# A coupling network's first-layer products issued between the other token group's layers, and its last half done by pairs of chunks

### What does this kernel compute?

```python
global_context = x.mean(axis=1, keepdims=True)
gf = _global_net(global_context, ...)           # 128 -> 64 -> 32 -> 1, gelu, gelu, sigmoid
out = x
for _ in range(3):
    tf = _coupling_net(out, ...)                # 128 -> 128 -> 64 -> 32 -> 1, three gelus, sigmoid
    combined = 0.7 * gf + 0.3 * tf
    coupling = 0.1 + adaptive_range * (combined - 0.5) * 2.0
    out = out + coupling * _twist(out)          # [o_r, o_i, p_r, p_i] -> [p_r, -p_i, -o_r, o_i]
return out
```

### What was edited?

Five things change, all in the coupling.

- Group 1's first two first-layer products are issued in the attention's end, behind group 0's third and fourth.
- The rest of the beginning is written out as `opening`: the third of these products stands between layers 3 and 4 of half (0, 0), the fourth behind layer 4. ScalarE's gelus are placed to match.
- `half(g, y, other, next_y)` now begins with layer 2. It issues the four turns of the other group and that group's next four first-layer products among its layers, so a half's own products have been issued in the half before. ScalarE's order follows.
- The last half, `closing`, does layers 3 and 4, the tanh, the factors and the products for each pair of chunks by itself. VectorE adds the last two quarters of the group to the residual, GpSimd the first two.
- SyncE stores group 1 as four quarters of 256 KB in place of two halves of 512 KB, GpSimd's two quarters first.

```diff
@@ -2331,6 +2331,8 @@
         if c == 0:
             pe.wait_ge(self.attended, self.exponentials)
         self.layer1_product(pe, 0, 0, c)
+        if c >= 2:
+            self.layer1_product(pe, 1, 0, c - 2)
...
+        def layer3_of_pair(g, p):
+            pe.wait_ge(g2_done[g], LAST * 2 + p + 1)
+            pe.matmul(bank(g, 2 + p)[0:64, :], w["cw3"][:], g2[g][:, p, :], start=True,
+                      stop=True).then_inc(l3_mm[g], 1)
+
+        def layer4_of_pair(g, p):
+            pe.wait_ge(g3_done[g], LAST + p + 1)
+            for t in range(TPC):
+                ins = pe.matmul(bank(1 - g, p)[:, t * 2:t * 2 + 2], g3_pair[p][:, t * P:t * P + P],
+                                w["cw4"][0:64, 0:2], start=True, stop=True)
+            ins.then_inc(l4_mm[g], 1)
...
-        def half(g, y, other, other_y):
-
-            if (g, y) != (0, 0):
-                layer1(g, y)
-            turning = 0 <= other_y < LAST
-            for c in range(GC):
-                if turning:
-                    turn(other, other_y, c)
-                if (g, y) == (0, 0) and c < 3:
-                    net_product(c)
-                if c < 2:
-                    layer2(g, y, c)
-                elif c == 2:
-                    layer3(g, y)
-                else:
-                    layer4(g, y)
-
+        def opening():
+
+            for p in range(2):
+                net_product(p)
+                layer2(0, 0, p)
+            net_product(2)
+            layer3(0, 0)
+            pe.wait_ge(net.net_act, 3)
+            net.layer1_product(pe, 1, 0, 2)
+            layer4(0, 0)
+            pe.wait_ge(attention.x_added, 1 + BATCH)
+            net.layer1_product(pe, 1, 0, 3)
+
+        def half(g, y, other, next_y):
+
+            layer2(g, y, 0)
+            layer2(g, y, 1)
+            turn(other, next_y - 1, 0)
+            turn(other, next_y - 1, 1)
+            layer3(g, y)
+            net.layer1_product(pe, other, next_y, 0)
+            turn(other, next_y - 1, 2)
+            layer4(g, y)
+            net.layer1_product(pe, other, next_y, 1)
+            turn(other, next_y - 1, 3)
+            net.layer1_product(pe, other, next_y, 2)
+            net.layer1_product(pe, other, next_y, 3)
+
+        def closing():
+
+            layer2(1, LAST, 0)
+            layer2(1, LAST, 1)
+            for p in range(2):
+                layer3_of_pair(1, p)
+            for p in range(2):
+                layer4_of_pair(1, p)
+
+        opening()
         for y in range(CYCLES):
-            half(0, y, 1, y - 1)
-            half(1, y, 0, y)
+            if y:
+                half(0, y, 1, y)
+            if y < LAST:
+                half(1, y, 0, y + 1)
+        closing()
...
+        def opening():
+            for p in range(2):
+                net_activation(p)
+                layer2(0, 0, p)
+            net_activation(2)
+            net.layer1_gelu(act, 1, 0, 0)
+            layer3(0, 0)
+            net.layer1_gelu(act, 1, 0, 1)
+            net.layer1_gelu(act, 1, 0, 2)
+            tanh(0, 0)
+            net.layer1_gelu(act, 1, 0, 3)
+
+        def half(g, y, other, next_y):
+            layer2(g, y, 0)
+            layer2(g, y, 1)
+            copy_back(other, next_y - 1, 0)
+            copy_back(other, next_y - 1, 1)
+            layer3(g, y)
+            net.layer1_gelu(act, other, next_y, 0)
+            copy_back(other, next_y - 1, 2)
+            tanh(g, y)
+            net.layer1_gelu(act, other, next_y, 1)
+            copy_back(other, next_y - 1, 3)
+            net.layer1_gelu(act, other, next_y, 2)
+            net.layer1_gelu(act, other, next_y, 3)
+
+        def layer3_of_pair(g, p):
+            act.wait_ge(l3_mm[g], LAST + p + 1)
+            act.activation(g3_pair[p], bank(g, 2 + p)[0:64, :], ACT.Gelu,
+                           bias=w["cb3"][0:64, 0:1]).then_inc(g3_done[g], 1)
+
+        def tanh_of_pair(g, p):
+            act.wait_ge(l4_mm[g], LAST + p + 1)
+            act.activation(tn[g][:, p * HT:p * HT + HT].rearrange("p (c t) -> p t c", c=2),
+                           bank(1 - g, p)[:, 0:HT].rearrange("p (t c) -> p t c", c=2), ACT.Tanh,
+                           bias=k.hb4[:, 0:1], scale=0.5).then_inc(tanh_done[g], 1)
+
+        def closing():
+            layer2(1, LAST, 0)
+            layer2(1, LAST, 1)
+            layer3_of_pair(1, 0)
+            layer3_of_pair(1, 1)
+            for p in range(2):
+                tanh_of_pair(1, p)
...
-        def factors(g, y):
+        def factors(g, own, tanhs, made):
+            dve.wait_ge(tanh_done[g], tanhs)
+            at = slice((g * GT + own.start) // 2, (g * GT + own.stop) // 2)
...
+        def products(g, y, h):
...
+        def closing():
+
+            for h in range(2):
+                factors(1, slice(h * HT, h * HT + HT), LAST + h + 1, LAST * 3 + h * 3 + 3)
+                products(1, LAST, h)
+            dve.wait_ge(turned[1], LAST * 4 + 4)
+            dve.wait_ge(x_plus[1], 1)
+            for quarter in (2, 3):
+                own = slice(quarter * TPC, quarter * TPC + TPC)
+                at = slice(GT + quarter * TPC, GT + quarter * TPC + TPC)
+                dve.tensor_tensor(k.x[:, at, :], k.x[:, at, :], prod[1][:, own, :], ALU.add).then_inc(x_final, 1)
+
         betas()
         for y in range(CYCLES):
             for g in G:
-                factors(g, y)
-                for h in range(2):
-                    twisted(g, y, h)
+                if (g, y) == (1, LAST):
+                    closing()
+                else:
+                    factors(g, slice(0, GT), y + 1, y * 3 + 3)
+                    for h in range(2):
+                        twisted(g, y, h)
...
+        pool.wait_ge(x_plus[1], 1)
+        pool.wait_ge(turned[1], LAST * 4 + 2)
+        for quarter in range(2):
+            own = slice(quarter * TPC, quarter * TPC + TPC)
+            at = slice(GT + quarter * TPC, GT + quarter * TPC + TPC)
+            pool.tensor_tensor(k.x[:, at, :], k.x[:, at, :], prod[1][:, own, :], ALU.add).then_inc(x_final_by_pool, 1)
...
-        for n in range(2 * GROUPS):
-            sp.wait_ge(x_final, n + 1)
-        sp.wait_ge(stored, 2 * GROUPS * 16)
+
+        def store(first, tiles):
+            sp.dma_start(dst[:, first:first + tiles, :], k.x[:, first:first + tiles, :]).then_inc(stored, 16)
+
+        for h in range(2):
+            sp.wait_ge(x_final, h + 1)
+            store(h * HT, HT)
+        for quarter in range(2):
+            sp.wait_ge(x_final_by_pool, quarter + 1)
+            store(GT + quarter * TPC, TPC)
+        for quarter in range(2):
+            sp.wait_ge(x_final, 3 + quarter)
+            store(GT + (2 + quarter) * TPC, TPC)
+        sp.wait_ge(stored, 6 * 16)
```

More of the change, by code:

```diff
@@ L2383, in coupling @@
     out_ready, x_plus = [k.sem(f"c_out{g}") for g in G], [k.sem(f"c_xplus{g}") for g in G]
-    x_final, stored = k.sem("c_x_final"), k.sem("out_stored")
+    x_final, x_final_by_pool, stored = k.sem("c_x_final"), k.sem("c_x_final_by_pool"), k.sem("out_stored")
     HT = GT // 2
@@ L2394, in coupling @@
     prod = [k.sb(f"c_prod{g}", [P, GT, DM], ctx=st) for g in G]
+    g3_pair = [g3[g][0:64, :] for g in G]
     def pe_program(pe):
@@ L2405, in net_product @@
                       stop=True).then_inc(net.net_mm, 1)
-        def layer1(g, y):
-            for c in range(GC):
[L2409 to L2414, removed]
         def layer2(g, y, p):
@@ L2472, in net_activation @@
                 act.activation(net.t3[:], o, ACT.Tanh, bias=k.hgb[:, 0:1], scale=0.5).then_inc(net.net_act, 1)
-        def layer1(g, y):
-            for c in range(GC):
-                net.layer1_gelu(act, g, y, c)
         def layer2(g, y, p):
@@ L2494, in copy_back @@
             act.activation(chunk(g, c), bank(g, c), ACT.Copy).then_inc(back_done[g], 1)
[L2496 to L2510, removed]
@@ L2512, in act_program @@
-        for y in range(CYCLES):
-            half(0, y, 1, y - 1)
-            half(1, y, 0, y)
+        def opening():
[22 more added lines that the diff above has]
+            net.layer1_gelu(act, other, next_y, 3)
@@ L2516, in dve_program @@
+        def closing():
[5 more added lines that the diff above has]
+                tanh_of_pair(1, p)
+        opening()
+        for y in range(CYCLES):
+            if y:
+                half(0, y, 1, y)
+            if y < LAST:
+                half(1, y, 0, y + 1)
+        closing()
     def dve_program(dve):
@@ L2525, in betas @@
             dve.wait_ge(net.prepared, 4)
-        def factors(g, y):
-            dve.wait_ge(tanh_done[g], y + 1)
+        def factors(g, own, tanhs, made):
+            dve.wait_ge(tanh_done[g], tanhs)
+            at = slice((g * GT + own.start) // 2, (g * GT + own.stop) // 2)
             for s, (alpha, b) in enumerate(((k.alpha, beta), (k.nalpha, k.nbeta), (k.alpha, beta))):
-                dve.scalar_tensor_tensor(out=cs[g][:, :, s].rearrange("p (b h) -> p b h", h=2),
```

(20 more changed lines are left out.)

1 line of the change is left out of this document (removed).

### Where does the old version spend its time?

The page is one execution under the profiler, slowest core; times in us unless marked ns, Lnnn a source line. Parts: engine busy times, 40 slices in busy tenths (PEclk is TensorE's granted clock), DMA queues, the critical chain, the costliest instruction groups (busy, mean ns, idle before and its releaser), DMA issues. The chain is left out here.

```text
span 1121.3 us, 30553 instructions
## 1 busy us (share of the span) xinstructions
PE 994.9 (89%) x10716; PEld 593.4 (53%) x10717; DVE 774.1 (69%) x1399; ACT 642.9 (57%) x1148; POOL 398.3 (36%) x563
## 2 busy tenths in 40 slices
PE   5389599999859999989899999999998699999895
PEld 2256488895534555546645555455555355555442
DVE  9754145543788799936677778777777788997345
ACT  3722144442537677763476576766755377777564
POOL 2154577775055455546000000000000555555111
PEclk9689599999979899999999999999998699999998
DMA  9578854542663233352000000000007533332002
GB/s 279 211 233 261 283 142 133 174 138 79 205 221 88 86 113 108 90 163 76 1 1 2 0 0 0 0 0 0 1 1 239 176 92 109 108 108 76 1 1 76
DMA packets 166618, 114.27 MB, mean 102 GB/s; under 512 B 15732, under 2 KB 160382, under 8 KB 166546
## 3 DMA queue, kind: packets, MB, share of 16 engines
q1 hardware_dynamic: 161938, 104.40, 30.9%
q0 software_dynamic: 4608, 8.93, 2.3%
HBM read 77.04 MB, written 37.29 MB: 102 GB/s over the span
## 5 line engine op out<-in xcount | busy, mean ns | idle before, releaser
L1628 ACT ACTIVATE at_p<-banks 128x512 f32<-128x512 f32 x384 | 222.9, 597 | 88.7 <-PE banks L1497 84.8
L1643 DVE TENSOR_REDUCE at_mx<-banks 128x12 f32<-128x1536 f32 x128 | 224.1, 1758 | 31.1 <-PE banks L1482 29.2
L1433 POOL TENSOR_SCALAR_AFFINE_SELECT at_p<-at_p 128x512 f32<-128x512 f32 x256 | 160.1, 637 | 141.5 <-ACT at_p L1628 135.2
L1497 PE MATMUL banks<-at_qbl,at_kst 128*128 128x512 f16 x384 | 144.9, 395 | 1.5 <-ACT at_p L1628 1.5
L2029 PE MATMUL banks<-f_h_hi,w_hi_h 128*128 128x512 f16 x256 | 97.3, 380 | 4.8 <-DVE f_h_lo L2194 2.7
L2015 POOL TENSOR_TENSOR x_res<-x_res,w_a2bo 128x512 f32<-128x512 f32 x8 | 10.2, 1277 | 254.0 <-DVE ln_z L1948 254.0
L2030 PE MATMUL banks<-f_h_lo,w_hi_h 128*128 128x512 f16 x256 | 97.0, 379 | 0.0
L2031 PE MATMUL banks<-f_h_hi,w_lo_h 128*128 128x512 f16 x256 | 97.0, 379 | 0.0
L422 POOL DMA_INDIRECT expert_rows<-xn_tok,slot x64 | 65.9, 1029 | 82.0 <-DVE slot L976 42.3
L1005 DVE TENSOR_TENSOR ex_h_sb<-ex_sg,banks 128x512 f32<-128x512 f32 x56 | 38.2, 687 | 69.3 <-ACT ex_sg L503 45.2
L1510 PE MATMUL banks<-at_p,at_va 128*32 128x256 f32 x1024 | 82.4, 383 | 0.0
(11 more groups left out here) (421 smaller groups left out, 2365.3 us busy)
## 6 DMA issues: line engine op xcount, KB each, us to landing
xnT<-kernel_padded SPq DMA_DIRECT2D x8, 1024.0 KB
at_qst<-at_q_stacked SPq DMA_DIRECT2D x32, 256.0 KB, 3.0
at_ksc<-at_k_stacked SPq DMA_DIRECT2D x32, 256.0 KB, 3.3
at_kst<-at_k_stacked SPq DMA_DIRECT2D x32, 256.0 KB, 2.8
at_qbl<-at_q_stacked SPq DMA_DIRECT2D x128, 64.0 KB, 1.9
expert_rows<-ex_h_sb SPq DMA_DIRECT2D x1, 5760.0 KB, 18.0
gate_up_then_rows<-expert_rows SPq DMA_DIRECT2D x20, 260.0 KB, 3.4
ssm_powers<-kernel_padded SPq DMA_DIRECT2D x4, 1024.0 KB, 6.4
```

The costliest lines, as they stand in the source:

```text
L1433: pool.affine_select(out=blk, in_=blk, compare_op=ALU.is_ge, fill=0.0, base=0, pattern=[[0, 4], [1, P]], channel_multiplier=-1).then_inc(p ...
L1497: pe.matmul(o, kst[m][:, g, kt * P:kt * P + P], qbl[m][:, g, :, qt * P:qt * P + P], start=True, stop=True).then_inc(t_mm, 1)
L1628: act.activation(dst, k.ps[:, turn_bank(old, g * 3 + n), :].rearrange("p (j q) -> p j q", j=4), ACT.Exp, scale=scale).then_inc(p_ready, 1)
L1643: dve.tensor_reduce(mx[:, batch[1], :, g * 4:g * 4 + 4].rearrange("p n j -> p j n"), k.ps[:, score_banks(batch, g), 0:3 * P].rearrange("p ...
```

### How fast was the old version?

| | us |
|---|---|
| median of three runs | 1121.0 |
| the three runs | 1120.88, 1121.0, 1124.98 |
| the profiled execution | 1122.84 |
| its span, first to last instruction | 1121.3 |
| of it, from the first layer 2 of the last half to the end | 15.3 |

### What was expected?

TensorE was taken as the bound, busy 10.10 of each 10.50 us half. Opening and woven halves gain 4.2, the closing loses 0.3: 3.9 us off the median of 1121.0 gives 1117.1 us, range 1114.8 to 1119.6.

### Did it help?

Run time went down by 0.69%.

The changed kernel took 1111.88 us (median of 7 runs, 1110.12 to 1116.35) against 1121.29 for the kernel before beside it (7 runs, 1119.99 to 1124.98): a ratio of 0.9931, 95% interval 0.9909 to 0.9953. That is 5.2 us less than the 1117.1 forecast, and outside the range of 1114.8 to 1119.6. The profiled execution took 1111.88, its span 1110.2, against 1122.84 and 1121.3.

The account below looks back on a forecast made before the run.

Parts of the forecast that it names:

- the length of a woven half: Each woven half of the coupling: TensorE never waits and takes 10.1 us, where a steady half took 10.50.
- The closing: The last half, by pairs with shared additions and smaller stores: 15.6 us against 15.3, a loss of 0.3.
- The opening: Start of the coupling: the woven half of group 1 begins at 1060.8, where the same work began at 1064.19.
- The stall: First woven half: group 0's first turn waits 0.62 us for VectorE, the only stall found.
- rival (4): Opening: the clock falls as before, leaving a gain of 2.6 us, 1118.4 us; chance 0.11.
- The waits: Woven halves: every input is ready before its place, so TensorE never waits; narrowest place 0.2 us, before the last product.
- The overlap of GpSimd's long addition: Woven halves: GpSimd's 4.52 us addition of x and z overlaps VectorE's next factors by about 0.2 us, hidden by slack.
- The slack ahead of the turn: Woven halves: 1.7 us to spare before the turn, hiding the 0.2 us overlap of GpSimd's addition with VectorE's factors.
- (1): Closing: VectorE and GpSimd overlap after all, gain 5.2 us, 1115.8 us; chance 0.12.
- (2): Closing: GpSimd starves and its late quarters hold up the stores, gain 2.3 us, 1118.7 us; chance 0.10.
- (3): Woven halves: some wait comes late and a half stays at 10.5 us, losing 1.6, 1118.7 us; chance 0.08.
- (5): Woven halves: the clock falls, each fall costing 1.5 us; with one in each half 1123.1 us; chance 0.04.

Follow-up runs that it names:

- the one with the hole: The changed kernel with group 1's first two first-layer products at the head of the opening; first filling product to the end took 69.5 us.
- the three later comparisons: The changed kernel, unchanged, run again beside the kernel before: 1115.71, 1114.47 and 1114.11 us, ratios 0.9950, 0.9955 and 0.9959.

### Why was the prediction wrong?

The median came out 5.2 us below the forecast. The coupling gained 6.2 where 3.9 were forecast, which is 2.3 of it; the other 2.9 lie ahead of the coupling and were put at nothing.

**The step that failed is the length of a woven half.** I added the old half's operations to 10.0, saw 10.10 busy in the earlier trace rows and took that. Measured: 9.54. The durations of the earlier trace rows belong to the places where they were read: layers 3 and 4 and the first turn had just waited, and the layer 2 pairs and the other turns stood singly between each other. I took them over to an order in which like often follows like and hardly anything waits, and took the busy time as work that could not shrink. In the new order the second layer 2 pair adds 0.86 (1.87 for two) and a turn behind a product takes 0.44. The terms: layer 2 2.02, measured 1.87; four turns 2.4 (0.65 and three of 0.58), measured 1.91; layer 3 1.10, measured 1.01; layer 4 1.05, measured 0.79; products 3.44, measured 3.97. In sum 0.45 less than 10.0, and 0.55 less than 10.1. From the start of the first woven half to the closing it was to be 41.0 (0.62 + 4 x 10.1); it is 39.0 (1055.91 to 1094.93). **2.0 of the missing 2.3 us in the coupling lie here.**

**The closing** was put at 15.6 and took 15.27. The mechanism was right in the main, the size a little too dear: first factors and products ended 6.9 after its start (6.85 forecast); GpSimd's additions were to cost VectorE their whole 2.56, and cost 2.04, so its last addition came at 11.98, not 12.4. GpSimd's quarters were ready at 8.3 and 9.5, not at 8.5 and 10.5, as its second addition went ahead of VectorE's products and not behind them. From there to the end it was 3.29 (3.2 forecast). Layer 3 by pairs took 0.93 each (0.86 taken), layer 4 by pairs 0.99 (1.05). That is the other 0.3: 3.9 + 2.0 + 0.3 = 6.2.

**The opening** was right. The woven half was to start at 1060.8 and its first turn at 1063.46, in the time of the trace of before. With the 4.9 us of difference ahead, the trace after has 1060.8 (1055.91) and 1063.5 (1058.58). The stall is 0.8 and not 0.62, since the layer 2 ahead of it is shorter. The clock stayed at 1.00, against rival (4), in all ten traces that have the new opening, the one with the hole among them; the runs do not show why.

**The waits** inside the woven halves were right but for one: the last product, with the narrowest margin (0.17), does wait for its copy in the shorter half. ScalarE's copy ends at 1093.75 in the third whole one, the product's weights are loaded at 1093.80, and the last two products take 1.95 instead of 1.72. The overlap of GpSimd's long addition with VectorE's next factors, put at 0.2, was larger: the first factor operation took 0.77 in one half and 1.57 in the next, against 0.24. The slack ahead of the turn hid the first, as forecast, and no turn waits for the second.

**The rivals.** (1) and (2), both engines beside each other and a starving GpSimd, did not come: GpSimd's two additions took 2.48, no longer than 1.28 each, and it was VectorE that waited. By the Trainium skill ("SBUF — State Buffer", "Who interferes with whom") the shared port pair is an exclusive lock, and issue order decides who blocks. The trace agrees: GpSimd began at 1101.96, just before the 8-column factor operation of 1102.01, which took 1.24 and ended at 1103.25, when GpSimd's first addition was over (1103.22). The Trainium skill says "for the whole instruction" there of VectorE's two-port modes; the trace shows as much for two inputs in SBUF. (3) and (5) did not come either.

**What no step had** is that the span ahead of the coupling differs by some us between executions of the same code: in the thirteen traces the coupling begins between 1038.6 and 1049.1. The forecast is the median of 1121.0 less 3.9, so the long step of the one trace does not enter it; but the range had no term for how far medians scatter. The changed kernel's four were 1111.88, 1115.71, 1114.47 and 1114.11, those of the kernel before beside it 1121.29, 1121.14, 1119.72 and 1119.37. With the coupling sized rightly the forecast would have been 1121.0 - 6.2 = 1114.8; the three later comparisons give a difference of 5.3 to 5.4. That would fit a coupling that gains 6.2 where the clock fell in the old opening and 4.8 (73.5 less 68.7) where it did not, both of which the traces show; how often each comes was not measured, and the intervals hold 6.2 as well. The 9.4 us of the first comparison are 3.2 more than the coupling gains, within that comparison's own interval. One pair of traces shows where the excess lay in them, not why those runs had it, and this stays open.

### What carries over to other kernels?

Busy time of an engine is not a floor for a reordered stretch: here the same operation took 1.05 behind a wait and 0.79 without one, or 0.58 behind another kind and 0.44 behind a product, so take each term from a row with the same neighbour, and where there is none, put the saving into the range. Before giving a second engine a share of additions, compare what it takes off the first with what it holds up: here 1.29 us against 2.04. And split the span at the edge of the change before reading a difference: what lies outside it may be scatter, and only another trace can tell.

### What did the runs show of the hardware?

- Layer 4's eight small matmuls, each with a weight load of its own, took 1.05 us behind a wait, and 0.79 behind a turn with its input ready; the weight loads then begin before the turn has ended (1090.52 against 1090.79 in the chain).
- A float32 product of 512 columns took 0.86 in a row of its like or behind a turn, 0.96 behind layer 4 and 1.06 behind layer 3.
- A layer 2 pair took 1.01 between two turns, and two pairs in a row 1.87; a turn took 0.58 behind layer 2, 0.49 behind layer 4 and 0.44 behind a product.
- Two VectorE instructions beside a GpSimd addition that reads SBUF lost 1.02 us each, one of them a factor operation of 0.22 us; beside a GpSimd fill of the same tiles they lost nothing.
- The clock behind the old opening fell to 0.50 in two traces of three with the same instructions in the same order (5.06 and 5.24 us for four products, 3.54 otherwise).
